# Layer 2 of a DLRM tower by half groups, with the dot products stationary in two column groups

### Which function is being tuned?

```python
e = jnp.stack([tbl_0[ids[:, 0]], ..., tbl_38[ids[:, 38]]], axis=1)        # 512 x 39 x 16
# W0: (39*39, 128), W1: (39*128, 128)
x1 = einsum('bid,bjd,ijh->bhd', e, e, W0)
x2 = einsum('bid,bjd,ijh->bhd', e, x1, W1)
z = sum(concat([x1, x2], axis=1), axis=-1)                                 # 512 x 256
h = concat([z, dense_ctx], axis=1)                                         # 512 x 272
h = maximum(h @ W_top1 + b_top1, 0)                                        # 512
h = maximum(h @ W_top2 + b_top2, 0)                                        # 256
y = h @ W_top3
```

### What does the change do?

Layer 2 now runs per half group (two blocks, 64 samples). The operands change sides: the dots of 64 samples are stationary (128x64) and the 128 columns of W1 move. Even fields go to rows 0 to 63 of the bank, odd fields to rows 64 to 127, so each half has two partial sums of [samples x h]. ScalarE copies them to `part`, and one folding matmul with two stacked identities adds and transposes them to z2. The number of layer 2 matmuls is 39 per half, 312 in all where there were 156, with the same 128 moving columns each. The tower steps of a group stand between the layer 2 of two halves, and one table of places serves all groups. In the tail only one half is left, its layer 2 ahead of the first-layer matmuls. The weights load in pieces (W1 in 13, arranged on the host so that a partition's row is contiguous), each issued when a product is ready.

```diff
-GROUP_TENSOR = (dict(layer2=6.22, rate=2.58, tower=(23.18, 26.7, 31.41)),
-                dict(layer2=6.11, rate=2.84, tower=(24.45, 27.61, 30.02)),
-                dict(layer2=6.49, rate=2.72, tower=(22.71, 30.79, 31.9)))
-GROUP_SCALAR = ((23.33, 26.23, 29.15, 32.32), (22.1, 26.57, 28.3, 32.76), (21.63, 26.88, 32.35, 75.59))
-GROUP_VECTOR = (23.59, 23.68, 25.09)
-def orders(tensor=TENSOR, scalar=SCALAR, vector=VECTOR, group_tensor=GROUP_TENSOR, group_scalar=GROUP_SCALAR,
-           group_vector=GROUP_VECTOR):
+HALF_TENSOR = dict(layer2=6.2, rate=6.5, fold=13.4)
+HALF_SCALAR = dict(part=13.0, z2=14.4)
+TOWER_TENSOR = (15.6, 29.2, 32.2)
+TOWER_SCALAR = (19.0, 31.6, 33.6)
+TOWER_VECTOR = 17.0
+def orders(tensor=TENSOR, scalar=SCALAR, vector=VECTOR):
     pe, act, dve = [], [], []
...
                     items.append((STEPS * k + steps, (name, k)))
                 else:
                     items.extend((STEPS * k + step, (name, k, n)) for n, step in enumerate(steps))
-    for g in range(GROUPS - 1):
-        end = STEPS * (GROUP // BLOCK) * (g + 1)
-        when = group_tensor[g]
-        pe.extend((end + when["layer2"] + i / when["rate"], ("layer2", g, i)) for i in range(FIELDS))
-        pe.extend((end + step, ("tower", g, n + 1)) for n, step in enumerate(when["tower"]))
-        act.extend((end + step, ("tower", g, n)) for n, step in enumerate(group_scalar[g]))
-        dve.append((end + group_vector[g], ("h1", g)))
+    for half in range(HALVES - 1):
+        end = STEPS * (HALF // BLOCK) * (half + 1)
+        pe.extend((end + HALF_TENSOR["layer2"] + i / HALF_TENSOR["rate"], ("layer2", half, i)) for i in range(FIELDS))
+        pe.append((end + HALF_TENSOR["fold"], ("fold", half)))
+        act.extend((end + step, (name, half)) for name, step in HALF_SCALAR.items())
+        if half % 2:
+            pe.extend((end + step, ("tower", half // 2, n)) for n, step in enumerate(TOWER_TENSOR))
+            act.extend((end + step, ("tower", half // 2, n)) for n, step in enumerate(TOWER_SCALAR))
+            dve.append((end + TOWER_VECTOR, ("h1", half // 2)))
     return [[what for _, what in sorted(items, key=lambda x: x[0])] for items in (pe, act, dve)]
...
             sp.dma_start(wtd_sb[:], wt1[2 * P:2 * P + DIM, :]).then_inc(dense_in, 16)
             sp.dma_start(bt1_sb[:], bt1).then_inc(dense_in, 16)
+            def load_w1(n):
+                sp.dma_start(w1_sb[:, THIRD * n:THIRD * n + THIRD, :], w1[:, THIRD * n:THIRD * n + THIRD, :]).then_inc(w1_in, 16)
+            def load_wt1(n):
+                sp.dma_start(wt1_sb[:, n, :], wt1[P * n:P * n + P, :]).then_inc(tower_in, 16)
+            def load_wt2(n):
+                sp.dma_start(wt2_sb[:, 2 * n:2 * n + 2, :], wt2[2 * P * n:2 * P * n + 2 * P, :].rearrange("(k p) n -> p k n", p=P))\
+                    .then_inc(tower_in, 16)
             def load_weights(k):
+                for t in range(TILES):
+                    n = TILES * k + t
+                    sp.wait_ge(prod_ready, n + 1)
+                    if n < FIELDS // THIRD:
+                        load_w1(n)
+                    elif t in (1, 2):
+                        load_wt1(t - 1)
+                    elif t in (3, 4):
+                        load_wt2(t - 3)
+                    else:
+                        sp.dma_start(wt3_sb[:], wt3).then_inc(tower_in, 16)
+                        sp.dma_start(bt2_sb[:], bt2).then_inc(tower_in, 16)
+            for k in range(BLOCKS):
+                if k < 3:
+                    load_weights(k)
                 if k == 0:
-                    sp.dma_start(wt1_sb[:], wt1[0:2 * P, :].rearrange("(k p) n -> p k n", p=P)).then_inc(tower_in, 16)
-                if k == 1:
-                    half = FIELDS // 2
-                    by_field = w1.rearrange("(i j) h -> j i h", i=FIELDS)
-                    sp.dma_start(w1_sb[:, 0:half, :], by_field[:, 0:half, :]).then_inc(w1_in, 16)
-                    sp.dma_start(w1_sb[:, half:FIELDS, :], by_field[:, half:FIELDS, :]).then_inc(w1_in, 16)
-                if k == 2:
-                    sp.dma_start(wt2_sb[:], wt2.rearrange("(k p) n -> p k n", p=P)).then_inc(tower_in, 16)
-                    sp.dma_start(wt3_sb[:], wt3).then_inc(tower_in, 16)
-                    sp.dma_start(bt2_sb[:], bt2).then_inc(tower_in, 16)
-            sp.wait_ge(zeroed, 3)
-            for k in range(BLOCKS):
+                    sp.wait_ge(zeroed, 3)
                 sp.wait_ge(ring_low, low_no["columns", k] + 1)
                 if k >= 2:
...
                 act.wait_ge(ring_full, n + 1)
                 if g >= 2 and at == 0:
-                    act.wait_ge(tower_full, NMLP * (g - 2) + 2)
+                    act.wait_ge(tower_full, NMLP * (g - 2) + 1)
                 nc.scalar.copy(dots[:, g % 2, :, at:at + SUB].rearrange("p i b -> p b i"),
                                ring[n % 2][:, 0:SUB * WIDE].rearrange("p (b i) -> p b i", i=WIDE))\
                     .then_inc(ring_drained, 1)
+            def store_part(half):
+                act.wait_ge(part_full, half + 1)
+                if half:
+                    act.wait_ge(fold_full, half)
+                nc.scalar.copy(part[:], tower[:, 0:P]).then_inc(part_stored, 1)
+            def store_z2(half):
+                g, at = divmod(half * HALF, GROUP)
+                act.wait_ge(fold_full, half + 1)
+                if g:
+                    act.wait_ge(tower_full, NMLP * (g - 1) + 1)
+                nc.scalar.copy(z2[:, at:at + HALF], tower[:, P:P + HALF]).then_inc(z2_stored, 1)
             def tower_step(g, step):
-                act.wait_ge(tower_full, NMLP * g + step + 1)
                 if step == 0:
-                    last = nc.scalar.copy(z2[:], tower[:, 0:GROUP])
+                    act.wait_ge(h1_summed, g + 1)
+                    nc.scalar.activation(h1[:], h1[:], ACT.Relu).then_inc(h1_ready, 1)
                 if step == 1:
-                    act.wait_ge(h1_summed, g + 1)
-                    last = nc.scalar.activation(h1[:], h1[:], ACT.Relu)
-                if step == 2:
+                    act.wait_ge(tower_full, NMLP * g + 2)
                     for n in range(H2 // P):
                         last = nc.scalar.activation(h2[:, n, :], tower[:, GROUP * n:GROUP * n + GROUP], ACT.Relu,
                                                     bias=bt2_sb[:, n:n + 1])
-                if step == 3:
-                    last = nc.scalar.copy(y[:, GROUP * g:GROUP * g + GROUP], tower[0:1, 0:GROUP])
-                last.then_inc(tower_drained, 1)
+                    last.then_inc(h2_ready, 1)
+                if step == 2:
+                    act.wait_ge(tower_full, NMLP * g + 3)
+                    nc.scalar.copy(y[:, GROUP * g:GROUP * g + GROUP], tower[0:1, 0:GROUP]).then_inc(y_stored, 1)
             def store_dense():
                 act.wait_ge(ring_full, 1)
...
                 pe.matmul(to, hi, diag[:, k % 2, s, 1, :], start=False, stop=False)
                 pe.matmul(to, lo, diag[:, k % 2, s, 0, :], start=False, stop=True).then_inc(ring_full, 1)
-            def second_layer(g, i):
+            def second_layer(half, i):
+                g, at = divmod(half * HALF, GROUP)
                 if i == 0:
-                    pe.wait_ge(w1_in, 32)
-                    if g:
-                        pe.wait_ge(tower_drained, NMLP * g)
-                    pe.wait_ge(ring_drained, ring_no["dot", 4 * g + 3, SUBS - 1] + 1)
-                mm = pe.matmul(tower[:, 0:GROUP], w1_sb[:, i, :], dots[:, g % 2, i, :],
-                               start=(i == 0), stop=(i == FIELDS - 1))
+                    if half == 0:
+                        pe.wait_ge(w1_in, 16 * (FIELDS // THIRD))
+                    elif half % 2 == 0:
+                        pe.wait_ge(h1_summed, g)
+                    else:
+                        pe.wait_ge(z2_stored, half)
+                        if g:
+                            pe.wait_ge(y_stored, g)
+                    pe.wait_ge(ring_drained, ring_no["dot", 2 * half + 1, SUBS - 1] + 1)
+                side = HALF * (i % 2)
+                mm = pe.matmul(tower[side:side + HALF, 0:P], dots[:, g % 2, i, at:at + HALF], w1_sb[:, i, :],
+                               start=(i < 2), stop=(i >= FIELDS - 2))
                 if i == FIELDS - 1:
-                    mm.then_inc(tower_full, 1)
+                    mm.then_inc(part_full, 1)
+            def fold(half):
+                pe.wait_ge(part_stored, half + 1)
+                pe.matmul(tower[:, P:P + HALF], part[:], ident_f[:, P:P + HALF], start=True, stop=True).then_inc(fold_full, 1)
             def tower_step(g, step):
-                pe.wait_ge(tower_drained, NMLP * g + step)
-                if step == 1:
+                if step == 0:
+                    pe.wait_ge(z2_stored, 2 * g + 2)
                     if g == 0:
-                        pe.wait_ge(tower_in, 16 * 4)
+                        pe.wait_ge(tower_in, 16 * 6)
```

(50 more changed lines are left out.)

### Where does the old version spend its time?

One profiled execution on the slowest core, in us unless ns is written; L12 is line 12 of the kernel. 1 busy time (PEld: TensorE's weight loads), 2 busy tenths in 40 slices (PEclk: granted clock), 3 DMA queues, 4 the chain that ended last, 5 costly groups with the idle time before them and its releaser, 6 DMA issues.

```text
span 255.2 us, 3934 instructions
## 1 busy us (share of the span) xinstructions
PE 203.4 (80%) x1198; PEld 161.2 (63%) x1212; DVE 180.9 (71%) x335; ACT 149.1 (58%) x284; POOL 160.1 (63%) x165
## 2 busy tenths in 40 slices
PE   0378385780988898999897979997979699998896
PEld 0123243560766586878585868886758588887795
DVE  2487495962999979797888879797979696961000
ACT  2034345580778775668496758495858394966202
POOL 4877777777777877777777777777777771000000
PEclk9999979797799999999999999999999999999999
DMA  6300024287331212121212111112111110110000
GB/s 163 98 6 6 7 31 90 32 229 187 46 87 23 30 13 28 13 27 14 25 15 26 16 22 17 20 21 22 19 18 22 18 21 14 16 24 7 0 3 0
DMA packets 27511, 9.40 MB, mean 37 GB/s; under 512 B 22513, under 2 KB 25585, under 8 KB 27490
## 3 DMA queue, kind: packets, MB, share of 16 engines
q1 hardware_dynamic: 22370, 7.86, 14.0%
q0 software_dynamic: 5120, 1.29, 7.0%
HBM read 6.50 MB, written 0.00 MB: 25 GB/s over the span
## 4 chain that ended last, share of the span: by engine, by line
POOL 44%; PE 19%; issue 17%; DMA 10%; DVE 8%; ACT 1%; POOLq 0%; DVEq 0%
POOL gathered L346 44%; DMA gathered<-table,rows 9%; PE tower L669 5%; PE copies L620 3%; DVE prod L418 2%; DVE turned L406 2%; PE ring L658 2%; PE ring L659 1%; PE ring L660 1%; DVE parts L397 1%; DVE columns L440 1%; DVE parts L394 1%; DVE parts L388 1%; DMA ids_sb<-ids 1%; PE sums L634 1%
## 5 line engine op out<-in xcount | busy, mean ns | idle before, releaser
L346 POOL DMA_INDIRECT gathered<-table,rows x160 | 159.8, 999 | 51.0 <-issue 45.4
L426 DVE TENSOR_TENSOR prod_lo<-prod,prod_hi 128x512 fp32r<-128x512 f32 x96 | 65.1, 692 | 0.8 <-ACT prod_hi L496 0.7
L418 DVE TENSOR_TENSOR prod<-first,copies 128x512 f32<-128x512 f32 x96 | 63.8, 680 | 1.8 <-ACT first L487 1.3
L496 ACT CAST prod_hi<-prod 128x512 fp32r<-128x512 f32 x96 | 58.6, 627 | 9.4 <-DVE prod L418 9.2
L620 PE MATMUL copies<-turned,sel_sb 128*128 128x512 bf16 x98 | 37.4, 424 | 32.2 <-DVE turned L406 32.0
L669 PE MATMUL tower<-dots,w_sb 128*128 128x128 f32 x312 | 47.9, 276 | 3.1 <-DVE turned L406 2.8
L669 PEld LDWEIGHTS tower<-dots,w_sb 128*128 128x128 f32 x312 | 45.7, 191 | 4.9 <-issue 1.0
L634 PE MATMUL sums<-prod_hi,w_hi 128*128 128x512 f32 x96 | 46.9, 488 | 0.1
L530 ACT COPY dots<-ring 128x320 f32<-128x320 f32 x64 | 43.5, 752 | 4.9 <-PE ring L660 4.1
L620 PEld LDWEIGHTS copies<-turned,sel_sb 128*128 128x128 bf16 x112 | 10.0, 101 | 47.6 <-DVE turned L406 37.9
L487 ACT COPY first<-copies 128x512 f32<-128x512 f32 x16 | 9.4, 587 | 52.2 <-remote 35.9
(11 more groups left out here) (85 smaller groups left out, 226.8 us busy)
## 6 DMA issues: line engine op xcount, KB each, us to landing
gathered<-table,rows POOLq DMA_INDIRECT x160
diag<-columns SPq DMA_DIRECT2D x128, 20.0 KB
wt_sb<-wt SPq DMA_DIRECT2D x2, 512.0 KB, 4.0
sel_f<-sel SPq DMA_DIRECT2D x1, 448.0 KB, 3.3
w0a<-w_ij SPq DMA_DIRECT2D x1, 448.0 KB, 5.2
w0b<-w_ji SPq DMA_DIRECT2D x1, 448.0 KB, 6.4
ids_sb<-ids SPq DMA_DIRECT2D x1, 85.0 KB, 2.0
ident_f<-ident SPq DMA_DIRECT2D x1, 64.0 KB, 3.1
```

What stands on the lines that cost most here:

```text
L346: pool.indirect_dma_start(gathered[0:n, k % NGATHER, q, :], None, table, bass.IndirectOffsetOnAxis(ap=rows[0:n, k, q:q + 1], axis=0)).then ...
L418: nc.vector.tensor_tensor(prod[:, m % NPROD, :], first[:, k % 2, :], copies[n % 3][:], ALU.mult)\
L426: nc.vector.tensor_tensor(prod_lo[:, m % NPART, :], prod[:, m % NPROD, :], prod_hi[:, m % NPART, :], ALU.subtract).then_inc(lo_ready, 1)
L496: nc.scalar.copy(prod_hi[:, m % NPART, :], prod[:, m % NPROD, :]).then_inc(hi_ready, 1)
```

### What were the times without the change?

| what | before |
|---|---|
| time, median of 3 runs | 255.44 us |
| profiled execution: its own time / span of its core | 256.97 us / 255.2 us |
| TensorE busy (matmuls) | 203.4 us, 80% |
| VectorE busy | 180.9 us, 71% |
| ScalarE busy | 149.1 us, 58% |
| GpSimd busy | 160.1 us, 63% |
| layer 2 matmul instructions, all groups | 312, 47.9 us, mean 276 ns |
| chain that ended last: GpSimd gathers | 44% of the span |

### Faster or slower?

The kernel now needs 10.3% more time.

The changed kernel takes 281.88 us, median of 10 runs (279.37 to 284.50), against 255.06 us before (252.72 to 257.25): ratio 1.1027, 95% interval 1.0978 to 1.1077. The profiled execution took 284.50 us, its span 282.7 us. An execution over 1.5% above the fastest of its kernel counts as slow: the ratio is of fast ones alone, and both profiled executions (284.50 us, and 256.97 us before) count as slow, so a difference of a microsecond or two between their rows may be theirs alone.

A forecast was written before the change was run, and what follows sets the result against it. The prediction took GpSimd's gathers to bound the kernel until 211.65 us, then TensorE in the drain and tail. Drain +3.9 us and tail -2.9 us gave net about +1 us, to 256.5 us, range 250 to 262.

The forecast's parts named there:

- The price of a matmul: Layer 2, tail and middle: 0.115 us if two column groups run side by side, 0.23 us if not; 0.14 us assumed.
- alternating with full-width work should spoil part of the overlap: Layer 2 matmuls: the reason given for assuming 0.14 us each instead of 0.115 us.
- The slack in a block: Blocks before the drain: TensorE catches up with every block, gathers set the pace; no time added there.
- The drain: Last block's transpose to tail: layer 2 from 2 to 5.5 us, tower steps -1.9 and about +2 us; +3.9 us together.
- The tail: First matmul after the dots to the z2 product: 12.0 us before, 9.1 us after, a gain of 2.9 us.
- The strongest way to the other side: Layer 2: no column-group overlap, 72 us instead of 36, about 264 us; slower by over 1% had chance 0.30.
- The other bound: Whole kernel: full overlap of the column groups everywhere gives about 252 us; faster by over 1% had chance 0.32.
- The weights: Weight loads: in pieces, earlier or later, they should move little, since TensorE catches up with every block.

### Why was the prediction wrong?

**The main cause.** The forecast was 256.5 us, no change to speak of; measured were 281.88 us, against 255.06 us before. The change took 27 us more because layer 2, in 64-column tiles, was sown between full-width matmuls in 89 stretches (unbroken runs of it), and each stretch cost TensorE about 0.3 us beyond its multiplying. With the 39 matmuls of a half in one stretch, and nothing else changed, the kernel took 256.73 us in place of 281.88 us, and TensorE's busy time fell from 241.2 to 216.0 us: 0.31 us for each of the 82 stretches that are gone. And column tiles alone, put into the kernel before with its order and work kept, made it 5.3% slower (268.23 us), with about 20 us more TensorE time in 77 stretches (24.3 us as recorded, of which 3 to 5 us are records missing in the trace before). The Trainium skill, in TensorEngine Tiling (Array Packing), Key Properties, says that a change of tiling mode, not just of the tile, drains TensorE. The traces are in line with that and give the price: going in, 0.32 us from the last matmul of x1 to layer 2 where it was 0.23 us, and about 0.2 us more from there to the next work, for the same amount of multiplying. That a drain fills this time no run shows.

**The price of a matmul: the step that failed.** The prediction asked only whether two column groups run side by side, took 0.115 us a matmul if they do and 0.23 us if not, and settled on 0.14 us for both the tail and the middle. They do run side by side: 39 matmuls took 4.48 us in the tail, 0.115 us each. But the price in the middle belongs to the stretch, a term that the sum did not have. Layer 2 was busy 59.3 us in all; less the tail, that is 0.20 us for each of 273 matmuls, and more with what the neighbours pay. A matmul alone took 0.37 us, above the supposed upper bound of 0.23 us. The doubt that "alternating with full-width work should spoil part of the overlap" was put at 0.025 us a matmul; it came to about 0.09 us (25.2 us over 273 matmuls), and most of it is not lost overlap.

The price could have been read before the change. The last tower step has a stationary of one column, and in the kernel before it, too, stood between full-width matmuls:

```profile
185.95 0.40 PE L636 MATMUL sums<-prod_hi,w_lo 128*128 128x512 f32 x1
186.27 0.60 PE L691 MATMUL tower<-h,wt_sb 128*1 128x128 f32 x4
186.80 0.50 PE L634 MATMUL sums<-prod_hi,w_hi 128*128 128x512 f32 x1
```

Going in took 0.32 us here too, and the four instructions held TensorE for 0.53 us, where four of full-width layer 2 took 0.37 us (157.09 to 157.46): 0.25 us in all. So a narrow stationary among full-width ones, here of one column, pays this without a second column group.

**The slack in a block.** The forecast said that TensorE "catches up with every block", so that only the drain and the tail counted. That held before, when it had some two microseconds of waiting in a block. The stretches used them up: GpSimd's waits for products rose from 3.1 to 16.0 us in total, and the last block's transpose came 18.9 us later. The forecast's sum had nothing in this place; only its rival at 264 us spoke of TensorE having no room left in a block. The slack should have been compared with the added work per block. How much of the price reaches the time depends on where the stretches stand: in the kernel before with column tiles alone, 77 stretches spread over the blocks cost 13 us; there GpSimd's waits stayed at 3.0 us, and the last block's transpose came 3.4 us late. The changed kernel puts the 12 or 13 stretches of a half into 6 of its 14 steps, some 4 us at 0.3 us each (an estimate) against two of slack. No run spread its 89 stretches, so this share is argued and not shown.

**The drain** (from the last block's transpose to the tail). Forecast +3.9 us in all; measured +9.1 us to the last matmul of x1 and +2.0 us from there to the tail. The +2.0 us are mostly the waits around the moved tower step (0.62 and 1.40 us), which the forecast had as about 2 us. With layer 2 in one stretch the two are +5.8 and +2.0 us, so about 3 us was the stretches. Of the other 5.8 us the forecast had 1.9 us; nearly all of the rest it had put at nothing: in both drains TensorE waits 2.1 us for dots and then runs for some microseconds at half the clock (mean 0.72 of full speed from 240 to 246 us, about 1.7 us lost), where before it was busy almost without a gap at the full clock.

**The tail.** Forecast a gain of 2.9 us, measured 3.8 us (12.0 to 8.3 us). The mechanism was right, and the size a little small, since the 39 matmuls took 4.48 us and not 5.5 us. With layer 2 in one stretch the gain is 4.0 us too, and the drain takes it back; that kernel ends 0.9% above the one before.

**The strongest way to the other side.** It was named as missing overlap, at 264 us. Overlap was missing only where a stretch has an odd number of matmuls (47 of 89; at about 0.1 us each some 5 us, an estimate from one matmul taking as long as two). The time was too low as a bound because a column tile among full-width matmuls pays for the change there and back, for which the rival had no term. The other bound, 252 us for full overlap, does not follow from the forecast's own terms either: with 39 x 0.115 = 4.5 us in drain and tail they give about 254.4 us.

**The weights.** Forecast to move little; with the weights in pieces alone, in the kernel before, the ratio was 1.0015 (0.9963 to 1.0067). Right.

### What carries over to other kernels?

Count how often TensorE would change between column-tiled and full-width work, not only how many matmuls there are; here a change there and back cost 0.25 to 0.3 us, more than the 0.23 us of the full-width matmul that was to be split. Column tiles belong in long stretches: 39 in a row ran at their full speed. Look in the old trace for any narrow stationary among full-width ones; its row may already show the price. And where another engine sets the pace, write down the slack per block of the engine that gets the new work before calling that work free.

### What did the runs show of the hardware?

- Two 64-column tiles over the same 128 rows overlap fully in float32, weight loads included: 78 instructions started 57 ns apart on average where full-width ones take 115 ns.
- From the start of a full-width matmul of x1 to the start of a column tile it took 0.32 us (0.23 us to full-width layer 2). Behind a stretch the first matmul of x1 was followed by the next after 0.33 us, little more than the 0.31 us after full-width layer 2. A stationary of one column paid the same 0.32 us going in. What exactly TensorE waits for inside the 0.3 us was not tried.
- In the tail of the changed kernel's profile the granted clock was half, 1.2 of 2.4 GHz, between 276 and 278 us, with matmuls 0.42 us apart that stand 0.22 us apart at the full clock; that accounts for the +1.3 us at the end of that execution. Before it TensorE had waited 1.40 and 1.07 us and then worked without a gap from 267.36 us. With layer 2 in one stretch a tail with the same instructions kept the full clock, so the column tiles alone did not bring the fall. In the drain of the changed kernel, and of the one with layer 2 in one stretch, the clock fell as well, after a wait of 2.1 us for dots; the same wait before 180.82 us in the changed kernel brought no fall. What brings it is open. The rows, drain and tail (window, busy us by engine, clock):

```profile
242.00:244.00 2.00, 2.00 (x13) 0.67 (x11) 1.75 (x4) 2.00 (x6) 0.00 (x0) 0.50 0.00 0
276.00:278.00 2.00, 2.00 (x11) 2.00 (x11) 0.00 (x0) 1.37 (x4) 0.00 (x0) 0.50 0.00 0
```
